# Down bias inside the first expert loop, a merge without bias in a new order of rounds, and routings in two groups

## The chip, the core and the metric

The kernel runs on one core of a Trainium2 chip (TensorE, VectorE, ScalarE, GpSimd, SyncE). The metric is the time of one execution on the device, in microseconds; lower is better. All data are float32.

## What is computed

Two layers over x of 16 batches x 128 tokens x 256 (2,048 tokens), each a gated cross attention and a gated mixture of experts:

```python
x = x + jnp.tanh(g_xattn[0]) * _L0_xattn_ref(_layernorm(x, axis=-1), L0_xattn_k, fside_S2_0, ctx_2048, ctx_2048, 8)
x = x + jnp.tanh(g_ffn[0]) * _L0_ffn_ref(_layernorm(x, axis=-1), L0_ffn_gate_w, ...)
x = x + jnp.tanh(g_xattn[1]) * _L1_xattn_ref(_layernorm(x, axis=-1), ctx_2048, mask_BxS2_bk0)
x = x + jnp.tanh(g_ffn[1]) * _L1_ffn_ref(_layernorm(x, axis=-1), L1_ffn_gate_weight, ...)
```

The first mixture takes 4 of 32 experts by the highest logits and has biases, that of the down projection among them:

```python
topk_logits, topk_idx = jax.lax.top_k(logits, K)
topk_weight = jax.nn.softmax(topk_logits.astype(jnp.float32), axis=-1)
outs = jax.lax.ragged_dot(activated, w_down, group_sizes) + b_down[gid]
y = jnp.sum(outs * topk_weight[..., None], axis=1).astype(x.dtype)
```

The second takes 8 of 32 by softmax probabilities, keeps those up to a cumulated share of 0.8, and has no bias.

## The kernel before

Each engine has a program of its own, and they meet by semaphores; nothing reorders them, so the order in which an engine's code stands is the order in which it works. Tokens lie in 16 tiles of 128 (`NT`); a pair is two tiles (`NQ` = 8 pairs). `bank0` to `bank7` are the PSUM banks.

1. *First attention*: a long convolution over 16 groups; its end are normalised tiles in `kept`.
2. *First routing*, `prepare(0)`. TensorE transposes the normalised tiles (`all_transposes`, L948) and multiplies them by the router (`logits`, L962); ScalarE and VectorE take turns to copy the transposes (VectorE: L1351). Then VectorE runs `parameters` (a reduction over the mask, L1209, and small constants), adds the router's bias, finds the highest values per tile (`v.max`, L1375), marks them (`match_replace`, L1397), builds the 0/1 mask of chosen experts (L1400), and from its totals (TensorE L973, VectorE L1411) a table of tiles by expert. TensorE keeps itself busy with products of ones (`keep_warm`, L889) while it waits.
3. *First expert loop*, `experts(0)`, in steps of two tiles of one expert each, as a pipeline by lags: at step V an engine works on pair V - lag. TensorE: `find_rows` lag 1 (L1018), `x_turn` 3 (L1027), `gate_up` 4 (bias L1050 from the one-hot weights `sel`, then L1052), `h_turn` 5 (L1060), `down` 6 (L1074). VectorE: `mark` 0, `index` 1, `first_half` 4 (clipping, L1525), `weigh` 6 (L1557), `second_half` 4. ScalarE: copies of transposes 3 and 5, `sigmoid` 4 (L788), `keep_weights` 2 (L776), in which it also writes `sel` (L781). GpSimd: two gathers (L582) at lag 1 and two scatters of weighted results to `y_table` (L595) at lag 6. The first 8 steps and the last ones are written out, the rest is a hardware loop with two steps to a body. The down bias is left out here.
4. *Merge stage*: `y_table` holds the four results of each token; SyncE reads them back pair by pair (L365), and the second attention's context into `memory` (L369). TensorE turns the combine weights `cw` (L1114), ScalarE copies them (L824), and TensorE's `bias` multiplies them by `down_b` (L1122). Then the second attention and the second router's logits run in rounds; `pairs(w, (part, lag), ...)` gives each engine its parts of round w, in the order written:

```python
# GpSimd
pairs(w, (sum_rows(2), -1), (sum_rows(1), -1), (scales(1), 0), (scales(2), 2), (sum_rows(0), -1))
# ScalarE
pairs(w, (turned_attn, 2), (first, 1), (turned_route, 3), (turned_x, 1), (second, 2), (exponent, 1))
# TensorE
pairs(w, (turn_attn, 2), (turn_route, 3), (readout, 2), (turn_x, 1), (route, 3), (scores, 1), (bias, -1))
# VectorE
pairs(w, (add_rows, 0), (add_readout, 2), (mask_scores, 1))
```

   GpSimd's `sum_rows` adds the four results in three adds (L629); `scales(1)` and `scales(2)` (L637 to L640) work out the scales of the two normalisations from the moments that VectorE takes after `add_rows` (L1596, L1599) and after `add_readout` (L1621, the residual add of the attention). ScalarE's `first` and `second` (both L835) normalise with them; `turned_attn` (L854) and `turned_x` (L842) copy transposes; TensorE's `scores` is L1141, `readout` L1157; VectorE's `mask_scores` is L1635 to L1641.
5. *Second routing*, `prepare(1)`: as the first, with a softmax (its first reduction is L1367, ScalarE's exponential L743) and the cut at 0.8 (seven running additions and ten other small operations) between maxima and marking.
6. *Second expert loop*, `experts(1)`, and the last sum and store.

## Time and profile before

| | us |
|---|---|
| three timed runs | 775.06, 775.36, 776.37 (median 775.36) |
| the profiled execution | 774.35, its span 772.6 |
| busy: TensorE / VectorE / ScalarE / GpSimd | 608.2 / 506.0 / 241.1 / 506.9 |
| first attention, to about | 131 |
| first routing | 131 to 184 |
| first expert loop with its start and end, 40 steps | 184 to 411 |
| merge stage with the second attention | 411 to 506 |
| second routing | 506 to 537 |
| second expert loop | 537 to 757 |
| last sum and store | 757 to 773 |

The span is what the profile covers. Starts are microseconds from its start. A row of the order of time gives start, length, engine, line of the kernel, operation, output and inputs, and a count; in brackets how long the engine had been idle and who ended that. The length of a pipelined TensorE product is longer than the distance to the next one, so distances between starts are the better measure there.

### The profile page before, as it was taken

To read this page: it belongs to the slowest core of one execution; us is meant where nothing else is said; L and a number is where in the kernel's file an instruction comes from. 1 tells how busy PE (TensorE), PEld (TensorE's weight loads), DVE (VectorE), ACT (ScalarE), POOL (GpSimd) and SP (SyncE) were. 2 spreads that over 40 slices of the span, in tenths; PEclk is the share of its full clock that TensorE was granted. 3 is DMA by queue.
4 is the path that set the end of the run, shared out by engine and by line. 5 is a ranking of instruction groups with operands and counts; after the bars stand their busy time and mean duration, and the time that the engine had idled before them with its cause. 6 is when DMAs were issued, how large, how long until landed. Compare 5 with 4: busy or idle time off the path is not lost.

```text
span 772.6 us, 13938 instructions
## 1 busy us (share of the span) xinstructions
PE 608.2 (79%) x3096; PEld 465.4 (60%) x3097; DVE 506.0 (65%) x1523; ACT 241.1 (31%) x785; POOL 506.9 (66%) x497
## 2 busy tenths in 40 slices
PE   4989999676877788787774776677999999999920
PEld 1444554643766666666652555534799888888820
DVE  5999998596777877878851566266556555555212
ACT  4441120140533334334321454302343333333200
POOL 5889996043677777777764986102468888888750
PEclk9999999898999999999986599568999999999985
DMA  8990003553232322222327933741244444444448
GB/s 280 398 382 0 1 10 154 152 147 79 76 103 76 96 74 82 82 83 90 96 84 297 401 138 126 243 112 38 63 76 77 79 81 80 72 78 74 74 45 326
DMA packets 49522, 96.98 MB, mean 126 GB/s; under 512 B 16964, under 2 KB 38085, under 8 KB 47184
## 3 DMA queue, kind: packets, MB, share of 16 engines
q1 hardware_dynamic: 30256, 62.35, 23.2%
q0 software_dynamic: 19200, 34.21, 20.1%
q8 instruction: 14, 0.23, 0.1%
q14 instruction: 20, 0.16, 0.1%
q10 hardware_dynamic: 32, 0.02, 0.0%
HBM read 71.65 MB, written 32.01 MB: 134 GB/s over the span
## 4 chain that ended last, share of the span: by engine, by line
DVE 25%; PE 19%; issue 19%; POOL 14%; DMA 13%; DVEq 5%; ACT 3%; SPq 1%; POOLq 0%; ACTq 0%
DMA acc<-X,idx_y 5%; PE bank L1043 4%; DVE scratch L1557 3%; DVEq L302 2%; POOL X L582 2%; DMA X<-table,idx_x 2%; POOL fold L514 2%; PE bank L1069 2%; POOL acc L598 2%; DVE xn L1508 2%; DVE found L1511 2%; POOL X L507 2%; PE bank L1052 2%; DVE vT L1535 1%; DMA wts<-y_table 1%
## 5 line engine op out<-in xcount | busy, mean ns | idle before, releaser
L598 POOL DMA_INDIRECT acc<-X,idx_y x60 | 95.5, 1592 | 25.1 <-issue 13.1
L582 POOL DMA_INDIRECT scratch<-table,idx_x x80 | 83.7, 1046 | 32.4 <-issue 22.1
L595 POOL DMA_INDIRECT y_table<-scratch,idx_y x80 | 80.6, 1008 | 28.0 <-issue 16.5
L902 PE MATMUL bank<-scratch,toep 128*128 128x512 f32 x192 | 88.7, 608 | 5.2 <-POOL scratch L498 2.5
L1043 PE MATMUL bank<-wts,scratch 128*128 x480 | 85.0, 330 | 2.2 <-issue 1.6
L1052 PE MATMUL bank<-wts,scratch 128*128 x320 | 81.9, 384 | 0.0
L582 POOL DMA_INDIRECT X<-table,idx_x x60 | 62.8, 1046 | 28.7 <-issue 14.9
L1043 PEld LDWEIGHTS bank<-wts,scratch 128*128 128x128 f32 x480 | 77.3, 190 | 7.0 <-issue 6.9
L902 PEld LDWEIGHTS bank<-scratch,toep 128*128 128x128 f32 x192 | 34.9, 193 | 48.3 <-issue 34.0
L1052 PEld LDWEIGHTS bank<-wts,scratch 128*128 128x128 f32 x320 | 55.9, 193 | 5.6
L1069 PE MATMUL bank<-wts,scratch 96*128 x240 | 56.7, 379 | 0.2 <-issue 0.2
L1018 PE MATMUL bank<-big,toep 128*128 x160 | 27.9, 297 | 28.3 <-DVE scratch L1516 18.3
L788 ACT ACTIVATE vT<-fold 128x256 f32<-128x256 f32 x40 | 16.7, 416 | 106.2 <-DVE fold L1525 106.2
L1557 DVE TENSOR_SCALAR X<-bank,X 128x256 f32<-128x256 f32 x60 | 26.3, 480 | 34.1 <-PE bank L1069 34.1
L1018 PEld LDWEIGHTS bank<-big,toep 128*128 128x128 f32 x160 | 21.2, 189 | 43.1 <-issue 43.0
L1069 PEld LDWEIGHTS bank<-wts,scratch 96*128 96x128 f32 x240 | 43.2, 190 | 5.2 <-issue 0.4
L776 ACT ACTIVATE X<-X (+1 forms) x120 | 24.6, 205 | 68.8 <-DMA X<-table,idx_x 67.1
L1497 DVE TENSOR_SCALAR toep<-iota_f,base,starts 16x128 f32<-16x128 f32 x80 | 26.5, 391 | 27.3 <-issue 27.3
L1074 PE MATMUL bank<-wts,mixed 128*128 x160 | 42.3, 389 | 0.0
L1298 DVE TENSOR_TENSOR prod<-bank,cols 128x512 f32<-128x512 f32 x64 | 40.9, 679 | 0.3 <-PE bank L902 0.3
L1013 PEld LDWEIGHTS bank<-big,scratch 128*128 128x128 f32 x240 | 32.1, 196 | 11.0 <-issue 9.8
L1013 PE MATMUL bank<-big,scratch 128*128 x240 | 33.2, 282 | 6.4 <-DVE scratch L1492 5.2
(258 smaller groups left out, 1353.5 us busy)
## 6 DMA issues: line engine op xcount, KB each, us to landing
wts<-in_experts SPq DMA_DIRECT2D x4, 3072.0 KB, 20.5
wts<-in_experts SPq DMA_DIRECT2D x4, 2560.0 KB, 9.4
wts<-y_table SPq DMA_DIRECT2D x8, 1024.0 KB, 13.0
table<-big SPq DMA_DIRECT2D x8, 512.0 KB, 3.1
cols<-in_ctx_cols SPq DMA_DIRECT2D x4, 512.0 KB, 8.4
big<-in_ctx_rows SPq DMA_DIRECT2D x4, 512.0 KB, 9.3
wts<-rev SPq DMA_DIRECT2D x4, 512.0 KB, 10.2
acc<-no_row SPq DMA_DIRECT2D x1, 2048.0 KB
```

Source lines behind the costliest of these rows:

```text
L582: g.indirect_dma_start(out=xt[:, p, t, :], out_offset=None, in_=table[m], in_offset=bass.IndirectOffsetOnAxis(ap=idx_x[:, p, t:t + 1], axi ...
L595: g.indirect_dma_start(out=y_table, out_offset=to, in_=y[:, p, t, :], in_offset=None, bounds_check=end, oob_is_err=False).then_inc(s[f"sc{ ...
L598: g.indirect_dma_start(out=acc[t], out_offset=to, in_=y[:, p, t, :], in_offset=None, bounds_check=end, oob_is_err=False, compute_op=ALU.add)\
L902: mm = t_.matmul(bank[n][:, :], toep[:, p, (lh - k) * P:(lh - k + 1) * P], kv[:, p, k, half * 512:(half + 1) * 512], start=(k == 0), stop= ...
L1013: mm = t_.matmul(bank[1][:, t * WT:(t + 1) * WT], marks_2[:, p, t, u, :], big[:, ds(e[n] * WT, WT)], start=(u == 0), stop=(u == 1))
L1018: mm = t_.matmul(bank[1][:, t * WT:(t + 1) * WT], marks[:, p, t, :], big[:, ds(e[t] * WT, WT)], start=True, stop=True)
L1043: mm = t_.matmul(bank[2 + p][:, t * 2 * P:t * 2 * P + 2 * I], xT_2[:, p, t * KB + k, u, :], wts[:, ds(e[n] * width + k * 2 * I, 2 * I)], s ...
L1052: mm = t_.matmul(dst, xT[:, p, (t * KB + k) * P:(t * KB + k + 1) * P], wts[:, ds(e[t] * width + k * 2 * I, 2 * I)], start=False, stop=(k = ...
L1069: mm = t_.matmul(bank[6 + p][:, t * D:(t + 1) * D], hT_2[0:I, p, t, u, :], wts[0:I, ds(e[n] * width + 4 * I, D)], start=(u == 0), stop=(u ...
L1074: mm = t_.matmul(bank[6 + p][:, t * D:(t + 1) * D], hT[0:I, p, t, :], wts[0:I, ds(e[t] * width + 4 * I, D)], start=True, stop=True)
L1298: v.tensor_tensor(prod[:, lh, half * 512:(half + 1) * 512].rearrange("p (n j) -> p n j", j=G), bank[n][:, :].rearrange("p (n j) -> p n j", ...
L1557: last = v.tensor_scalar(y[:, p, t, :], bank[6 + p][:, t * D:(t + 1) * D], wt_rows[:, ds(2 * v_ + t, 1)], None, ALU.mult)
```

## The change

- *Down bias*: `down_b` moves into `down_pair` (two halves of 256 columns, the second zero), in a rounded and a remainder row per expert. In the first loop `down_bias` puts it into the bank ahead of the down products, at lag 5, and the down products add to it. `sel` is written by a part of its own, `select`, at lag 3.
- *Merge*: no turned weights, no `bias`; `sum_rows` is one add of 1,024 elements, `add_rows` adds two halves. Each engine has a new order of parts. Half of the context is loaded before the first expert loop's end, into `prod`; the 0/1 rows of the home positions are built after round 1.
- *Routings*: in the first, the mask's reduction and the constants stand between copies, and the choice of experts runs for tiles 0 to 7 and then 8 to 15. In the second, for 12 tiles and then 4.

```diff
@@ TensorE, first expert loop
-                                       wts[0:I, ds(e[t] * width + 4 * I, D)], start=True, stop=True)
+                                       wts[0:I, ds(e[t] * width + 4 * I, D)], start=False, stop=(t == 1))
...
+                def down_bias(v, p):
+                    if isinstance(v, int) and v == 0:
+                        pe.wait_ge(s_down, 2)
+                    wait(pe, s["y"], v - 1)
+                    t_.matmul(bank[6 + p][:, :], sel[:, p, 0, :], down_pair[:, :, :], start=True, stop=False)
+                    mm = t_.matmul(bank[6 + p][:, D:2 * D], sel[:, p, 1, :], down_b[:, :], start=False, stop=False)
+                    mm.then_inc(s["db"], 1)
...
+                    if m == 0 and due(v, over, 5):
+                        down_bias(v - 5, 1 - p)
                     if due(v, over, 5):
                         h_turn(v - 5, 1 - p)
@@ ScalarE, first expert loop
-                    if m == 0:
-                        wait(act, s["gu"], v - 1)
-                        for t in range(2):
-                            last = a.activation(sel[:, p, t, :], eye2[:, ds(e[t], 1)].to_broadcast([P, P]), ACT.Copy)
-                        last.then_inc(s["sel"], 1)
+                def select(v, p):
+                    e = experts_of(ACTIVATION, v)
+                    wait(act, s["db"], v - 1)
+                    for t in range(2):
+                        last = a.activation(sel[:, p, t, :], eye2[:, ds(e[t], 1)].to_broadcast([P, P]), ACT.Copy)
+                    last.then_inc(s["sel"], 1)
...
                     if due(v, over, 2):
                         keep_weights(v - 2, p)
+                    if m == 0 and due(v, over, 3):
+                        select(v - 3, 1 - p)
@@ merge stage: GpSimd
-                pairs(w, (sum_rows(2), -1), (sum_rows(1), -1), (scales(1), 0), (scales(2), 2), (sum_rows(0), -1))
+                pairs(w, (scales(1), 0), (sum_rows, -1), (scales(2), 2))
@@ ScalarE
-                pairs(w, (turned_attn, 2), (first, 1), (turned_route, 3), (turned_x, 1), (second, 2), (exponent, 1))
+                if w == NQ + 2:
+                    second(NQ - 1, 1)
+                    act.wait_ge(N[1]["e0"], 1)
+                    a.activation(lg[:, 0:NT - 4, :], lg[:, 0:NT - 4, :], ACT.Exp).then_inc(N[1]["e1"], 1)
+                    turned_route(NQ - 1, 1)
+                    continue
+                pairs(w, (second, 3), (turned_attn, 2), (first, 1), (turned_x, 1), (turned_route, 3), (exponent, 1))
@@ TensorE
-            for w in range(-1, NQ + 3):
-                pairs(w, (turn_attn, 2), (turn_route, 3), (readout, 2), (turn_x, 1), (route, 3), (scores, 1), (bias, -1))
+            for w in range(NQ + 3):
+                pairs(w, (turn_attn, 2), (readout, 2), (turn_x, 1), (turn_route, 3), (scores, 1), (route, 3))
@@ VectorE
-                pairs(w, (add_rows, 0), (add_readout, 2), (mask_scores, 1))
+                pairs(w, (add_rows, 0), (mask_scores, 1), (add_readout, 2))
@@ routings, VectorE
+                if m == 0:
+                    first, second = slice(0, NT // 2), slice(NT // 2, NT)
+                    turned(1)
+                    validity()
+                    turned(3)
+                    parameters()
+                    turned(5)
+                    v.memset(routed[:, :, NE:], NONE[m])
+                    biased(0)
+                    turned(7)
+                    link(v.memset(top[:, first, K:8], NONE[m]))
+                    take(first)
+                    biased(1)
...
+                    for of in (slice(0, NT - 4), slice(NT - 4, NT)):
+                        probabilities(of)
+                        highest(of)
+                        keep_to_threshold(of)
+                        take(of)
```

`turned(n)` is the copy of a pair's transposes, `biased` adds the router's bias and finds the maxima, `take` marks.

Three places show how instructions move. `[waits ...]` names the semaphores that an instruction waits for; `ISA` and `TENSOR_LOAD` of `tab_i` read expert numbers into registers.

ScalarE in the body of the first expert loop, from the copy of the hidden rows (`mixed`) on, before:

```order
L799 ACTIVATE mixed<-bank 128x256 [waits M0_dn]
L302 ISA
L302 TENSOR_LOAD tab_i
L771 ISA
L776 ISA [waits M0_ld0]
L776 ACTIVATE scratch<-scratch 128x2
L776 ISA
L776 ACTIVATE scratch<-scratch 128x2
L781 ISA [waits M0_gu]
L781 ACTIVATE sel<-eye 128x128
L781 ISA
```

And now:

```order
L301 ISA
L301 TENSOR_LOAD tab_i
L771 ISA
L776 ISA [waits M0_ld0]
L776 ACTIVATE scratch<-scratch 128x2
L776 ISA
L776 ACTIVATE scratch<-scratch 128x2
L301 ISA
L301 TENSOR_LOAD tab_i
L784 ISA [waits M0_db]
L784 ACTIVATE sel<-eye 128x128
L784 ISA
```

`sel` (L781, now L784) is written after a second read of expert numbers, for the pair before the one of `keep_weights` (L776), and waits for `down_bias` (`M0_db`) where it waited for the gate products.

ScalarE in a full round of the merge stage, before:

```order
L854 ACTIVATE scratch<-bank 128x256 [waits C_ro,C_at]
L835 ACTIVATE toep<-X,shift,rstd 128x256 [waits C_tr,C_r1]
L835 ACTIVATE toep<-X,shift,rstd 128x256
L860 ACTIVATE scratch<-bank 128x512 [waits N1_l,N1_tr]
L842 ACTIVATE scratch<-bank 128x512 [waits C_s,C_tr]
L835 ACTIVATE big<-X,shift,rstd 128x256 [waits C_r2]
L835 ACTIVATE big<-X,shift,rstd 128x256
L848 ACTIVATE scratch,psum_row<-scratch,smax 128x128 [waits C_sb]
L848 ACTIVATE scratch,psum_row<-scratch,smax 128x128
```

And now:

```order
L834 ACTIVATE big<-X,shift,rstd 128x256 [waits C_r2]
L834 ACTIVATE big<-X,shift,rstd 128x256
L853 ACTIVATE scratch<-bank 128x256 [waits C_ro,C_at]
L834 ACTIVATE toep<-X,shift,rstd 128x256 [waits C_tr,C_r1]
L834 ACTIVATE toep<-X,shift,rstd 128x256
L841 ACTIVATE scratch<-bank 128x512 [waits C_s,C_tr]
L859 ACTIVATE scratch<-bank 128x512 [waits N1_l,N1_tr]
L847 ACTIVATE scratch,psum_row<-scratch,smax 128x128 [waits C_sb]
L847 ACTIVATE scratch,psum_row<-scratch,smax 128x128
```

The second normalisation (`big`, released by `C_r2`) stood ahead of the exponential (L848) and stands at the head of the round, a pair later.

VectorE in a full round, behind the moments of the merged rows, before:

```order
L1615 RECIPROCAL rinv<-psum_row 128x2 [waits C_e]
L1616 TENSOR_TENSOR rinv<-rinv,valid_t 128x2 [waits s_chain]
L1621 SCALAR_TENSOR_TENSOR X<-bank,rinv,X 128x256 [waits C_ro,s_chain]
L1621 SCALAR_TENSOR_TENSOR X<-bank,rinv,X 128x256
L1605 BN_STATS stats<-X 128x6 [waits C_x]
L1605 BN_STATS stats<-X 128x6
L1608 BN_AGGR mv<-stats 128x2 [waits s_chain]
L1608 BN_AGGR mv<-stats 128x2
L1635 SCALAR_TENSOR_TENSOR scratch<-mask_u,bank 128x256 [waits C_at,C_s]
L1639 TENSOR_REDUCE smax<-scratch 128x2 [waits C_sb]
L1641 TENSOR_SCALAR smax<-smax 128x2 [waits C_sb]
```

And now:

```order
L1665 SCALAR_TENSOR_TENSOR scratch<-mask_u,bank 128x256 [waits C_at,C_s]
L1669 TENSOR_REDUCE smax<-scratch 128x2 [waits C_sb]
L1671 TENSOR_SCALAR smax<-smax 128x2 [waits C_sb]
L1645 RECIPROCAL rinv<-psum_row 128x2 [waits C_e]
L1646 TENSOR_TENSOR rinv<-rinv,valid_t 128x2 [waits s_chain]
L1651 SCALAR_TENSOR_TENSOR X<-bank,rinv,X 128x256 [waits C_ro,s_chain]
L1651 SCALAR_TENSOR_TENSOR X<-bank,rinv,X 128x256
L1635 BN_STATS stats<-X 128x6 [waits C_x]
L1635 BN_STATS stats<-X 128x6
L1638 BN_AGGR mv<-stats 128x2 [waits s_chain]
L1638 BN_AGGR mv<-stats 128x2
```

The masking of the scores (`C_s`) stood behind the residual add of the attention (L1621, now L1651) and stands ahead of it.

## Rows read from the trace of the kernel before

**Rows 1.** Order of time, TensorE: the search for rows, first and last of 28.

```profile
231.71 0.61 PE L1018 MATMUL bank<-big,toep 128*128 x4
...
379.31 0.71 PE L1018 MATMUL bank<-big,toep 128*128 x4
```

**Rows 2.** Page, costliest groups: count | busy, mean ns of one | idle before, releaser.

```profile
L595 POOL DMA_INDIRECT y_table<-scratch,idx_y x80 | 80.6, 1008 | 28.0 <-issue 16.5
```

**Rows 3.** Order of time, a step and a half of the first expert loop.

```profile
305.86 0.87 DVE L1557 TENSOR_SCALAR scratch<-bank,scratch 128x256 f32<-128x256 f32 x2
...
307.07 0.36 PE L1050 MATMUL bank<-in_bp,sel 128*128 128x256 f32 x1
...
309.11 0.38 PE L1060 MATMUL bank<-ident,skipv 128*128 128x128 f32 x2
...
309.33 1.03 PE L1074 MATMUL bank<-wts,mixed 128*128 x4
...
310.74 0.42 DVE L1525 TENSOR_SCALAR fold<-bank 128x256 f32<-128x256 f32 x1
...
312.26 0.35 ACT L776 ACTIVATE scratch<-scratch  x2 [0.37 <-issue]
...
312.35 0.36 PE L1050 MATMUL bank<-in_bp,sel 128*128 128x256 f32 x1
...
312.51 0.51 ACT L781 ACTIVATE sel<-eye 128x128 fp32r x2
```

**Rows 4.** Order of time, merge stage: first and last residual add, and one warm round.

```profile
436.80 0.88 DVE L1621 SCALAR_TENSOR_TENSOR X<-bank,rinv,X 128x256 f32<-128x256 f32 x2 [1.00 <-PE bank L1157]
...
451.04 0.38 ACT L854 ACTIVATE scratch<-bank 128x256 f32<-128x256 f32 x1 [0.53 <-PE bank L1149]
...
451.32 1.08 ACT L835 ACTIVATE xn<-X,shift,rstd 128x256 f32<-128x256 f32 x2
...
452.72 0.88 DVE L1621 SCALAR_TENSOR_TENSOR X<-bank,rinv,X 128x256 f32<-128x256 f32 x2 [0.77 <-PE bank L1157]
...
453.86 1.14 PE L1141 MATMUL bank<-cols,scratch 128*128 128x128 f32 x8
...
454.90 0.22 POOL L637 TENSOR_SCALAR var_e<-mv 128x2 f32<-128x2 f32 x1
...
455.04 0.42 DVE L1635 SCALAR_TENSOR_TENSOR scratch<-mask_u,bank 128x256 f32<-128x256 uint8 x1 [0.37 <-PE bank L1141]
...
455.95 0.17 DVE L1641 TENSOR_SCALAR smax<-smax 128x2 f32<-128x2 f32 x1
...
456.55 1.09 ACT L835 ACTIVATE big<-X,shift,rstd 128x256 f32<-128x256 f32 x2 [2.80 <-POOL shift L640]
...
496.95 0.88 DVE L1621 SCALAR_TENSOR_TENSOR X<-bank,rinv,X 128x256 f32<-128x256 f32 x2 [3.01 <-PE bank L1157]
```

**Rows 5.** Windows: PE, PEld, DVE, ACT, POOL busy (count), PEclk, DMA share, GB/s.

```profile
434.00:508.00 74.00, 52.31 (x251) 41.96 (x251) 40.79 (x124) 33.26 (x82) 40.74 (x71) 0.75 0.56 199
```

**Rows 6.** Order of time, the score products of a late round.

```profile
489.46 2.06 PE L1141 MATMUL bank<-cols,scratch 128*128 128x128 f32 x8
```

**Rows 7.** Chain that ended last, first routing: start, us, engine, output, line.

```profile
153.70 2.20 DVE valid L1209
157.72 1.60 DVE top L1375 x16
159.54 2.81 DVE scratch L1397 x17
```

**Rows 8.** Order of time, first routing: TensorE's warming products, VectorE's reduction of the totals.

```profile
154.75 6.17 PE L889 MATMUL bank<-ones 128*128 128x512 f32 x14
...
165.70 0.68 DVE L1411 TENSOR_REDUCE n_e<-bank 128x32 f32<-128x512 f32 x1
```

**Rows 9.** Order of time, VectorE in the second routing: first reduction and mask.

```profile
505.66 0.63 DVE L1367 TENSOR_REDUCE row<-bank 128x16 f32<-128x512 f32 x1
...
517.52 0.69 DVE L1400 TENSOR_TENSOR skipv<-scratch 128x512 f32<-128x512 f32 x1
```

More of the change, by code:

```diff
@@ L127, in bass_flamingo_gated_two_layers_kernel @@
         in_bp = sb("in_bp", [P, 2 * P], fp32r)
[L128 removed]
+        down_pair = sb("down_pair", [P, 2, D], fp32r)
+        down_b, no_row = down_pair[:, 0, :], down_pair[:, 1, :].bitcast(fp32)
         top = sb("top", [P, NT, 8])
@@ L340, in experts @@
                 if m == 0:
+                    for n in range(2):
+                        sp.dma_start(down_raw[n * NE:(n + 1) * NE, :], down_bias0).then_inc(s_par2, 16)
                     moved = x_moved.rearrange("(t i b) d -> b i t d", t=NT, i=G)
@@ L1110, in _ @@
             experts(0)
-            for t in range(NT):
-                c, n = divmod(t, TPC)
-                mm = t_.matmul(bank[c][0:NE, n * P:(n + 1) * P], cw[:, t * NE:(t + 1) * NE], ident[:, :], start=True, stop=True)
-                if n == TPC - 1:
-                    mm.then_inc(N[0]["cwp"], 1)
-            pe.wait_ge(N[0]["cwt"], NCH)
-            def bias(q, p):
-                wait(pe, C["add"], q)
-                for j in range(2):
-                    mm = t_.matmul(bank[1][:, j * D:(j + 1) * D], lgT_all[:, (2 * q + j) * P:(2 * q + j + 1) * P], down_b[:, :],
-                                   start=True, stop=True)
-                mm.then_inc(C["bd"], 1)
             def turn_x(q, p):
@@ L1357, in prepare, with probabilities @@
-                values = routed[:, :, 0:NE]
-                v.memset(routed[:, :, NE:], NONE[m])
-                if m == 0:
-                    for c in range(NCH):
+                values = routed[:, :, 0:NE]
+                def probabilities(of):
+                    count = of.stop - of.start
+                    logits = bank[0 if of.start == 0 else 1][:, of.start * NE:of.stop * NE].rearrange("p (t e) -> p t e", t=count)
+                    dve.wait_ge(s["l"], of.stop // 2)
+                    over = lambda a, k: a[:, of].unsqueeze(2).to_broadcast([P, count, k])
+                    link(v.tensor_reduce(row1[:, of], logits, AX.X, ALU.max))
+                    v.tensor_tensor(lg[:, of, :], logits, over(row1, NE), ALU.subtract).then_inc(s["e0"], 1)
+                    dve.wait_ge(s["e1"], 1 if of.start == 0 else 2)
+                    link(v.tensor_reduce(row1[:, of], lg[:, of, :], AX.X, ALU.add))
+                    link(v.reciprocal(row2[:, of], row1[:, of]))
+                    link(v.tensor_tensor(values[:, of, :], lg[:, of, :], over(row2, NE), ALU.mult))
@@ new lines, in highest, with keep_to_threshold @@
+                def highest(of):
+                    for t in range(of.start, of.stop):
+                        last = v.max(top[:, t, :], routed[:, t, 0:NE])
+                    link(last)
+                def keep_to_threshold(of):
+                    count = of.stop - of.start
+                    link(v.tensor_reduce(row1[:, of], top[:, of, :], AX.X, ALU.add))
+                    link(v.tensor_scalar(row1[:, of], row1[:, of], 1e-12, None, ALU.max))
+                    link(v.reciprocal(row2[:, of], row1[:, of]))
+                    link(v.tensor_tensor(tcum[:, of, :], top[:, of, :], row2[:, of].unsqueeze(2).to_broadcast([P, count, K]),
+                                         ALU.mult))
+                    for k in range(1, K):
+                        link(v.tensor_tensor(tcum[:, of, k], tcum[:, of, k], tcum[:, of, k - 1], ALU.add))
+                    v.memset(act_k[:, of, 0:1], 1.0)
+                    link(v.tensor_scalar(act_k[:, of, 1:K], tcum[:, of, 0:K - 1], THRESHOLD, None, ALU.is_lt))
+                    link(v.tensor_tensor(top[:, of, :], top[:, of, :], act_k[:, of, :], ALU.mult))
+                    link(v.scalar_tensor_tensor(out=top[:, of, :], in0=act_k[:, of, :], scalar=NONE[m], in1=top[:, of, :],
+                                                op0=ALU.add, op1=ALU.add))
@@ new lines, in take, with turned, biased @@
+                def take(of):
+                    for t in range(of.start, of.stop):
+                        last = v.match_replace(taken[:, t, :], top[:, t, :], routed[:, t, :], GONE[m])
+                    link(last)
+                def turned(n):
+                    dve.wait_ge(s["tr"], n + 1)
+                    v.tensor_copy(xT_all[:, :, 2 * n * P:2 * (n + 1) * P],
+                                  bank[4 + n % 4][:, :].rearrange("p (k n) -> p k n", k=KB)).then_inc(s["xv"], 1)
+                def biased(n):
+                    dve.wait_ge(s["l"], n + 1)
+                    for c in range(2 * n, 2 * n + 2):
@@ L1396, in prepare @@
-                for t in range(NT):
-                    last = v.match_replace(taken[:, t, :], top[:, t, :], routed[:, t, :], GONE[m])
-                link(last)
+                    highest(slice(n * NT // 2, (n + 1) * NT // 2))
+                if m == 0:
+                    first, second = slice(0, NT // 2), slice(NT // 2, NT)
[10 more added lines that the diff above has]
+                    biased(1)
+                    link(v.memset(top[:, second, K:8], NONE[m]))
+                    take(second)
+                else:
+                    v.memset(routed[:, :, NE:], NONE[m])
+                    for of in (slice(0, NT - 4), slice(NT - 4, NT)):
[3 more added lines that the diff above has]
+                        take(of)
@@ L1563, in step @@
                         mark(v_, p)
+                    if m == 0 and isinstance(v_, int) and v_ == 2 and not over:
+                        dve.wait_ge(s_down, 1)
+                        v.tensor_tensor(down_b[NE:2 * NE, :], down_raw[NE:2 * NE, :], down_b[NE:2 * NE, :].bitcast(fp32),
+                                        ALU.subtract).then_inc(s_down, 1)
                     if due(v_, over, 1):
```

119 lines of the change are left out of this document (39 added, 80 removed).

## The prediction

> **What bounds the kernel now.** I first read the loop of the first expert layer in the order of time, then the rounds of the merge stage, then the two routings, looking in each for what ended the last wait.
>
> In the expert loop every second step begins with TensorE's search for rows: the first of these rows starts at 231.71, the last at 379.31, 28 steps on, so two steps take 147.6 / 14 = 10.54 us [rows 1]. Three engines are near that pace. VectorE goes from its weighing at 305.86 to its next clipping at 310.74 without a pause (4.88 us, the long one of the two ways around, with the loop's branch in it) [rows 3]. GpSimd issues two gathers and two scatters a step; a scatter takes 1.008 us and 28.0 / 80 = 0.35 us before it, so four make 5.4 us [rows 2]. TensorE is less tight: its last down product ends at 310.36, 1.1 us before VectorE, by its pace, would take it (305.86 + 5.6 = 311.5) [rows 3]. ScalarE writes the one-hot weights (L781) a whole step ahead of need: its write at 312.51 serves the gate products after those at 312.35 [rows 3].
>
> In the merge stage eight pairs of batches go through a chain over all engines. The residual add of the attention (L1621) starts at 436.80 for the first pair and at 496.95 for the last: 60.15 us for seven rounds, 8.6 each [rows 4]. TensorE's clock stands at its lower level (1.2 of 2.4 GHz) for a part of this stage: the same score products take 1.14 us at 453.86 and 2.06 at 489.46; the mean granted clock of 434 to 508 is 0.75 [rows 5, 6]. The order in which each engine takes its parts of a round decides the pace, so I walk it below.
>
> **The change, part by part.**
>
> *First routing.* VectorE no longer reduces the mask (2.20 us) and builds constants behind the last copy but in the gaps between copies, and the first eight tiles are chosen while TensorE still works. Now the copy ends at 153.70 and the mask of chosen experts starts at 159.54 + 2.81 = 162.35 [rows 7]. After: 8 match operations (half of 2.81: 1.4) to 155.2, two of four bias adds (0.4, an estimate out of the 1.82 us between 155.90 and 157.72), 8 maxima (half of 1.60: 0.8), 8 more matches (1.4), a memset: 157.9, which is 4.4 us earlier. But TensorE's warming products fill 154.75 to 160.92 and stand ahead of the totals; the totals take some 1.1 us (an estimate: two of that run's fourteen passes, 6.17 / 14 = 0.44 each, and 0.2 to hand over), so the reduction that now starts at 165.70 can start at 162.1 [rows 8]. **Gain 3.6 us**, bounds 2 and 4.4. The two new loads of the down bias and the move of x behind them are queue time on SyncE that ends before the routing does.
>
> *Expert loop.* Removed: nothing. Added on TensorE per step: a product of 512 columns and one of 256 (fp32r), ahead of the transposes of the hidden rows. Ten passes of 256 columns (two bias, eight gate) take 307.07 to 309.11, 0.204 us each [rows 3], so the pair costs 3 x 0.204 = 0.6 us. The Trainium skill's page "TensorE: Matmul & The Clock Gate", section "Wait — 56ns, not 53.3ns?", gives N / 2.4 GHz + 2.5 ns, hence 0.33 us for the pair; the row for 256 columns is twice that rule, and by the rule the sum below would be about 5 us less.
> The greater cost is a wait. The one-hot weights of pair v are now written at lag 3, behind the gathered weights of pair v + 1, and are needed at lag 4, in TensorE's very next step. By today's times they would be ready at 312.51 + 0.51 = 313.02, where TensorE wants them at 312.35 [rows 3]; and the selection now reads its expert numbers again, for which I take the 0.37 us that stand idle before the row at 312.26. Behind TensorE's wait are both gate products, the new pair, the transposes and the down products; VectorE's weighing waits for those. That closes a ring over two steps: weighing to clipping 4.88; clipping to the gathered weights 310.74 to 312.26, 1.52; to the end of the one-hots 0.76; second read of the numbers 0.37; gate products 2.04; new pair 0.6; transposes and down products 309.11 to 310.36, 1.25; two hand-overs, 0.1. Sum **11.5 us** where 10.54 is measured: 1.0 more. The 80 scatters mean 40 steps; the first six run before the ring is full, so 17 rings: **+16 us**. Lower bound: if the ring has slack that I don't see, TensorE's own time rises by 1.2 us per two steps, which the 1.1 us per step free before the weighing can take up: 0 to 2. Upper: a pair of 0.85 and a number read of 0.6 us, 17 x 1.44 = +25. A gain has no source here.
> The memory load of 1 MB now runs beside the first gathers, and VectorE has one small subtraction in its third step: **+1 us** (0 to 3).
>
> *Merge.* Gone: 16 small products and four ScalarE copies (they end beside the load of the rows), 16 bias products, GpSimd's three adds of 512 per pair become one of 1024. Two VectorE adds stay two. None of this is on the ring that the new order makes, so it is priced at nothing; its cover is the ring's own waits. What counts is the order. In ScalarE's round the second normalisation (now of pair w - 3) stands first; in VectorE's the masking of the scores stands ahead of the residual add. The normalisation needs GpSimd's scales, these the residual add of the round before. The ring, from rows of one warm round [rows 4]: second normalisation 1.09; attention copy 451.04 to 451.32, 0.28; first normalisation, transposes, copy to the score products 451.32 to 453.86, 2.54; scores to mask 455.04, 1.18; mask, maximum, scale to 455.95 + 0.17, 1.08; two tiny operations 2 x 0.17; residual add with its moments to GpSimd 452.72 to 454.90, 2.18; GpSimd's scales to the normalisation 456.55, 1.65. Sum **10.3 us**. In the order of before masking and residual add are on separate parts of a round, and so a round was shorter. At the low clock the scores cost 0.92 more (2.06 less 1.14) and what precedes them about as much again: 12.2. TensorE's work is less per round than now and its idle time longer, so I don't count on the high level: 11.5. Six rounds and a last one without scores (2.18 + 1.65 + 1.09 + 451.04 to 452.72, 1.68 = 6.6): 6 x 11.5 + 6.6 = 75.6, against 60.15: **+15 us**, bounds +8 (all high) and +21 (all low). The first pair's rows arrive as now and lose GpSimd's wait for the second pair's, but its scores then stand behind the new order; the residual add of the first pair stays near 436.80 (-2 to +2).
>
> *Second routing.* Now 20.57 us pass from the last residual add at 496.95 to the mask at 517.52, 11.86 of them in VectorE's choice from 505.66 on [rows 9]. After, VectorE starts with 12 tiles once the moments are done (2.0), waits some 1.4 for ScalarE's exponential, and pays about 15 operations of 0.2 us twice: 2.0 + 1.4 + 11.9 + 3.3 + 0.5 for the second exponential = 19.1. **Gain 1.5 us** (0 to 4).
>
> **Sum.** -3.6 + 16 + 1 + 15 - 1.5 = +27 us on the profiled execution's own 774.35, hence 801.8; the median of the runs shown, 775.36, stands 1.0 higher: **803 us**.
>
> **Rivals.**
> - *Only the merge ring closes.* For it: TensorE ends 1.1 us before the weighing and ScalarE idles for much of a step. Then the loop costs 2 instead of 16: 789.
> - *Only the loop's ring closes.* The merge's rounds already average 8.6, some at the low clock; if engines slip against each other so that the normalisation never waits, rounds stay there: 803 - 15 = 788.
> - *Faster.* GpSimd's three adds are what sets a merge round today, and the ring is none, because the scales of a pair are ready before ScalarE comes to it. It decides if the eight terms above sum below 8.6. Rounds then fall by the 1.7 us or so that two adds fewer save, 7 x 1.7 = 12; with the routings' 5.1 and a loop at +2: 775.4 - 12 - 5.1 + 2 = 760. Against it: the normalisation at 456.55 starts 1.65 after GpSimd's release at 454.90, so it is released by it, not late [rows 4].
> - *Nothing.* The routings' 5 us cancel a small cost of both stages: 775. The change does what it says: the order of instructions shows all three parts.
>
> **Chances.** Both rings 0.70; merge ring alone 0.12; loop's ring alone 0.08; other sums on the slower side 0.02; no change 0.02; faster 0.06. A measurement of this kernel tells 0.2% (1.6 us) from nothing. Slower by more than that 0.92, within 0.02, faster 0.06. The range takes in both one-ring cases at their cheap side and the loop's and merge's upper bounds in part: 784 to 818.
>
> **What would show it.** Loop: ScalarE's selection releases TensorE's bias product (L1050 of now) in most steps, and two steps take 11.3 to 11.8 us. Merge: the residual adds 10 to 12 us apart, ScalarE's second normalisation waiting for GpSimd at the head of each round, TensorE's clock low for over half of it. First routing: the totals' reduction near 162. Rounds of under 9 us or a loop of 10.6 would prove the ring concerned wrong.

## The result and the profile after

The changed kernel takes 817.75 us (median of four runs, 816.98 to 818.08), the kernel before 775.87 (775.06 to 776.99): ratio 1.0537, interval 1.0519 to 1.0556. It is 42 us slower where 27 were forecast. The profiled execution of the changed kernel has a span of 815.2 us, 42.6 more than that of before.

Cutting both spans at the same five instructions shows where they lie. Counted are the last pass of the first attention's convolution (starts at 120.42 before, 122.40 after), TensorE's first and last search for rows, and the first and last residual add:

| | before | after | difference |
|---|---|---|---|
| to the last convolution pass | 120.42 | 122.40 | +2.0 |
| to the first search | 63.79 | 58.87 | -4.9 |
| first to last search (expert loop) | 195.10 | 216.48 | +21.4 |
| to the first residual add | 57.49 | 59.34 | +1.9 |
| first to last residual add (merge rounds) | 60.15 | 80.91 | +20.8 |
| to the end | 275.65 | 277.2 | +1.5 |

The first line is mostly scatter of the start: little differs there but the order of some loads, and in the twelve profiled executions of the experiments below the same pass begins anywhere between 120.19 and 122.28 us. Read with it, the second line is a gain of 2.9 us: the first search starts at 181.27 in place of 184.21.

**The expert loop.** In order of time, two of TensorE's searches, again 28 steps apart (the 11th and the 39th; [rows 1] shows the 12th and the 40th):

```profile
230.30 0.71 PE L1023 MATMUL bank<-big,toep 128*128 x4 [1.01 <-issue]
...
392.67 0.71 PE L1023 MATMUL bank<-big,toep 128*128 x4 [0.94 <-issue]
```

28 steps in 162.37 us: 11.60 for two steps. [rows 1] give 10.54; the 28 steps from the 11th search of before take 149.22 us, 10.66 for two. The ring of the prediction can be walked once around, from one write of the one-hot weights (L784) to that two steps later:

```profile
311.93 0.51 ACT L784 ACTIVATE sel<-eye 128x128 fp32r x2 [0.51 <-issue]
...
312.54 0.36 PE L1055 MATMUL bank<-in_bp,sel 128*128 128x256 f32 x1 [0.19 <-issue]
...
314.41 0.59 PE L1088 MATMUL bank<-down_pair,sel 128*128 128x512 f32 x1
...
314.96 0.38 PE L1065 MATMUL bank<-ident,skipv 128*128 128x128 f32 x2
...
316.37 0.88 DVE L1584 TENSOR_SCALAR scratch<-bank,scratch 128x256 f32<-128x256 f32 x2 [0.64 <-PE bank L1079]
...
318.01 0.36 PE L1055 MATMUL bank<-in_bp,sel 128*128 128x256 f32 x1 [0.93 <-ACT sel L784]
...
321.30 0.42 DVE L1552 TENSOR_SCALAR fold<-bank 128x256 f32<-128x256 f32 x1
...
322.08 0.36 ACT L802 ACTIVATE mixed<-bank 128x256 f32<-128x256 f32 x1
...
322.73 0.35 ACT L776 ACTIVATE scratch<-scratch  x2 [0.28 <-issue]
...
323.58 0.51 ACT L784 ACTIVATE sel<-eye 128x128 fp32r x2 [0.51 <-issue]
```

One-hots to gate products 0.61, gate products to bias pair 1.87, pair to transposes 0.55, transposes to VectorE's weighing 1.41 (VectorE waits 0.64 us there, where the row at 305.86 in [rows 3] shows no wait), weighing to clipping 4.93, clipping to the gathered weights 1.43, and 0.85 to the next one-hots: 11.65. One line of the page adds up all steps: TensorE's gate bias products and what ended the idle time before them:

```profile
L1055 PE MATMUL bank<-in_bp,sel 128*128 128x256 f32 x80 | 33.0, 413 | 26.4 <-ACT sel L784 19.0
```

The one-hots end the wait in 19 of the 40 steps, about once around the ring of two steps, and account for 19.0 of the 26.4 us; the prediction had said "in most steps".

**The merge rounds.** VectorE's residual adds, the second and third (they answer to L1621 in [rows 4]):

```profile
469.15 0.88 DVE L1651 SCALAR_TENSOR_TENSOR X<-bank,rinv,X 128x256 f32<-128x256 f32 x2
...
481.82 0.88 DVE L1651 SCALAR_TENSOR_TENSOR X<-bank,rinv,X 128x256 f32<-128x256 f32 x2
```

From first to seventh they take 73.6 us, 12.3 each, and the last round 7.3. One round, the longest of the six, again walked around the ring:

```profile
481.82 0.88 DVE L1651 SCALAR_TENSOR_TENSOR X<-bank,rinv,X 128x256 f32<-128x256 f32 x2
...
483.69 0.66 DVE L1628 TENSOR_TENSOR X<-X,wts 128x512 f32<-128x512 f32 x1
483.87 0.56 POOL L633 TENSOR_SCALAR var_e<-mv 128x2 f32<-128x2 f32 x1 [6.30 <-DVE mv L1638]
484.38 0.69 DVE L1629 TENSOR_TENSOR X<-X,wts 128x512 f32<-128x512 f32 x1
484.51 1.13 POOL L634 TENSOR_TENSOR rstd<-var_e,minus_half 128x2 f32<-128x2 f32 x1
...
486.27 1.09 ACT L834 ACTIVATE big<-X,shift,rstd 128x256 f32<-128x256 f32 x2 [3.84 <-POOL shift L636]
...
486.62 0.71 POOL L634 TENSOR_TENSOR rstd<-var_e,minus_half 128x2 f32<-128x2 f32 x1
...
487.69 2.07 PE L1159 MATMUL bank<-prod,scratch 128*128 128x256 f32 x4 [4.76 <-ACT scratch L853]
...
491.30 2.07 PE L1143 MATMUL bank<-cols,scratch 128*128 128x128 f32 x8
...
493.41 0.42 DVE L1665 SCALAR_TENSOR_TENSOR scratch<-mask_u,bank 128x256 f32<-128x256 uint8 x1 [7.26 <-PE bank L1143]
...
494.79 0.88 DVE L1651 SCALAR_TENSOR_TENSOR X<-bank,rinv,X 128x256 f32<-128x256 f32 x2
```

VectorE has nothing for 7.26 us, ScalarE for 3.84, TensorE for 4.76, GpSimd for 6.30: each waits for the next one around. The windows view of this stage (columns as in [rows 5]) shows TensorE busy for 41 of 81 us and its clock at 0.67. [rows 5] has 0.75 for a stretch that takes in more than the rounds; the same cut of the kernel before, first to last residual add, has 0.79. Now and before:

```profile
457.00:538.00 81.00, 41.48 (x188) 34.14 (x189) 32.17 (x105) 28.55 (x73) 30.16 (x52) 0.67 0.38 136
```

```profile
437.00:497.00 60.00, 43.58 (x225) 35.89 (x223) 35.38 (x108) 29.58 (x75) 36.44 (x65) 0.79 0.55 197
```

**The routings.** The totals' reduction of the first now starts at 163.06, in [rows 8] at 165.70. Against the last convolution pass that is 40.66 and 45.28 us. In the second, mask after last residual add: 557.58 - 538.00 = 19.58, before 20.57 [rows 9].

### The profile page after: what moved, and what is told of

It is laid out like the page before. It is cut to its first block, busy times and chain, and to the rows that moved or that the text cites. A ratio compares the mean times of both kernels' runs of the same rounds, so it can differ in the third digit from the quotient of the medians.

```text
span 815.2 us, 13983 instructions
## 1 busy us (share of the span) xinstructions
PE 614.7 (75%) x3112; PEld 475.0 (58%) x3113; DVE 508.7 (62%) x1545; ACT 243.7 (30%) x783; POOL 499.1 (61%) x481
## 4 chain that ended last, share of the span: by engine, by line
PE 47%; issue 14%; DVE 13%; DMA 10%; POOL 7%; ACT 4%; ACTq 3%; DVEq 1%; SPq 0%; POOLq 0%
PE bank L1057 8%; PE bank L907 7%; PE bank L1048 6%; PE bank L1074 4%; DMA acc<-X,idx_y 3%; DMA X<-table,idx_x 3%; PE bank L1079 2%; PE bank L1032 2%; PE bank L1055 2%; PE bank L1159 2%; ACTq L301 2%; PE bank L1018 2%; PE bank L1143 1%; PE bank L1023 1%; DMA scratch<-acc 1%
## 5 line engine op out<-in xcount | busy, mean ns | idle before, releaser
L583 POOL DMA_INDIRECT scratch<-table,idx_x x80 | 86.4, 1080 | 43.8 <-DVE idx_x L1541 20.5
L599 POOL DMA_INDIRECT acc<-X,idx_y x60 | 95.5, 1592 | 26.6 <-issue 11.5
L1055 PE MATMUL bank<-in_bp,sel 128*128 128x256 f32 x80 | 33.0, 413 | 26.4 <-ACT sel L784 19.0
L776 ACT ACTIVATE X<-X (+1 forms) x120 | 24.6, 205 | 71.0 <-DMA X<-table,idx_x 69.0
L1584 DVE TENSOR_SCALAR scratch<-bank,scratch 128x256 f32<-128x256 f32 x80 | 35.0, 479 | 15.5 <-PE bank L1079 15.1
L633 POOL TENSOR_SCALAR var_e<-mv 128x2 f32<-128x2 f32 x16 | 5.2, 327 | 58.6 <-DVE mv L1638 58.2
L1023 PE MATMUL bank<-big,toep 128*128 x160 | 26.4, 287 | 18.4 <-issue 16.2
## 6 DMA issues: line engine op xcount, KB each, us to landing
wts<-rev SPq DMA_DIRECT2D x4, 512.0 KB, 10.3
```

The source lines that it names most:

```text
L583: g.indirect_dma_start(out=xt[:, p, t, :], out_offset=None, in_=table[m], in_offset=bass.IndirectOffsetOnAxis(ap=idx_x[:, p, t:t + 1], axi ...
L599: g.indirect_dma_start(out=acc[t], out_offset=to, in_=y[:, p, t, :], in_offset=None, bounds_check=end, oob_is_err=False, compute_op=ALU.add)\
L1023: mm = t_.matmul(bank[1][:, t * WT:(t + 1) * WT], marks[:, p, t, :], big[:, ds(e[t] * WT, WT)], start=True, stop=True)
L1055: t_.matmul(dst, sel[:, p, t, :], in_bp[:, :], start=True, stop=False)
L1584: last = v.tensor_scalar(y[:, p, t, :], bank[6 + p][:, t * D:(t + 1) * D], wt_rows[:, ds(2 * v_ + t, 1)], None, ALU.mult)
```

## The experiments

Each is the changed kernel with one or more edits; those of 8 and 9 build on the last kernel of 7. Two theories stood at first: the two rings of the prediction, and against them that TensorE's low clock (merge) and its longer work (loop) set the pace.

**1. VectorE's order in the merge.**

```diff
-                pairs(w, (add_rows, 0), (mask_scores, 1), (add_readout, 2))
+                pairs(w, (add_rows, 0), (add_readout, 2), (mask_scores, 1))
```

> The changed kernel with one edit: in the merge stage VectorE takes the residual add ahead of the masking again. Theory (a ring through all engines, closed by VectorE taking the residual add behind the masking, sets the 12.3 us between residual adds): the ring falls apart into residual add, GpSimd's scales, second normalisation, attention copy, readout; rounds come to 7.2 us at the high clock and 9.7 at the low one, 8.7 in the mean, so some 22 us less than the changed kernel, 796. Rival (TensorE's low clock sets the pace, the order of VectorE does not matter): rounds stay near 12, and the time near 817.

792.41 us (ratio to before 1.0209, 1.0171 to 1.0248): 25 less than the changed kernel. The residual adds go from 454.22 to 515.13, 60.9 us in place of 80.9, a round 8.7. The clock did not rise with it:

```profile
454.00:515.00 61.00, 44.07 (x195) 36.93 (x196) 34.19 (x108) 28.23 (x74) 31.62 (x57) 0.67 0.51 185
```

So the order alone made the rounds long. The edit also brought the first residual add forward, from 59.3 to 55.3 us behind the last search, since it stands ahead of the masking of the next pair.

**2. ScalarE's order in the merge.**

```diff
-                pairs(w, (second, 3), (turned_attn, 2), (first, 1), (turned_x, 1), (turned_route, 3), (exponent, 1))
+                pairs(w, (turned_attn, 2), (first, 1), (turned_x, 1), (second, 3), (turned_route, 3), (exponent, 1))
```

> The changed kernel with one edit: in the merge stage ScalarE takes the second normalisation behind the copy for the score products instead of at the head of its round (VectorE's order as changed). Theory: the same ring is opened at its other end; what is left is second normalisation, route transposes, scores, mask, residual add, scales: 8.1 us at the high clock, 11.1 at the low one, so 9.5 in the mean for six rounds and a short last one, some 19 us less than the changed kernel, 799. Rival (only VectorE's order matters): rounds stay near 12, 817.

798.74 us (1.0306, 1.0275 to 1.0337), 19 less. The residual adds take 63.2 us: 9.9 for each full round and 4.0 for the last. The same ring, opened at its other end.

**3. All orders of before.** The three `pairs` lines of ScalarE, TensorE and VectorE as before, the second normalisation at lag 2. GpSimd keeps its new order.

> The changed kernel with all orders of the merge rounds on TensorE, ScalarE and VectorE as before (the sum of rows stays one add, and there is no bias). Theory: rounds as before or somewhat shorter, 7.8 to 10.6 us, 8.6 in the mean; 21 us less than the changed kernel, 797. Rival (the new sum of rows and the missing bias products, which let the clock fall, are what makes rounds long): rounds over 10, above 805.

799.3 us (1.0297, 1.0263 to 1.0331): 18 less where 21 were expected. The residual adds take 66.9 us, 9.6 a round where 8.6 was expected, and the kernel before needs 60.15 with the same orders on these three engines, three adds on GpSimd and 16 bias products more. One difference that shows is the clock:

```profile
455.00:522.00 67.00, 41.13 (x198) 36.26 (x199) 36.46 (x111) 29.04 (x75) 32.42 (x57) 0.68 0.49 180
```

TensorE had less to do and its clock stood lower, 0.68 in place of 0.79. Here the rival may have a part. The clock alone does not set the round, though: the kernel of experiment 1 had 0.67 and took 60.9 us.

**4. One-hot weights ahead of the gathered weights.**

```diff
-                    if due(v, over, 2):
-                        keep_weights(v - 2, p)
                     if m == 0 and due(v, over, 3):
                         select(v - 3, 1 - p)
+                    if due(v, over, 2):
+                        keep_weights(v - 2, p)
```

> The changed kernel with one edit: in the first expert loop ScalarE writes the one-hot weights ahead of the gathered weights of the next pair, so that their wait for the gather and their 0.35 us leave the ring. Theory (the wait for the one-hot weights sets the pace): two steps take 0.5 to 0.7 us less than 11.60, 11.0, and 17 of them 10 us less: 808. Rival (TensorE's longer work or GpSimd's four transfers set the pace): 11.6 stays, 817.

798.06 us (1.0285, 1.0251 to 1.0319), 20 less: twice what was expected. From first to last search the loop takes 200.57 us in place of 216.48, so 15.9 of it lie there, where 10 were expected. Searches at 229.67 and 378.27 give 10.61 for two steps, the pace of before (10.66 over the same steps). One piece of ScalarE shows why the expectation was small:

```profile
314.15 0.36 ACT L802 ACTIVATE mixed<-bank 128x256 f32<-128x256 f32 x1
...
314.64 0.51 ACT L784 ACTIVATE sel<-eye 128x128 fp32r x2
...
315.61 0.35 ACT L776 ACTIVATE scratch<-scratch  x2 [0.47 <-issue]
```

Copy to one-hots is 0.49, where the changed kernel had 322.08 to 323.58, 1.50. The 1.0 us consists of the 0.35 us operation and the gaps ahead of both (0.28 and 0.51): the second reading of expert numbers cost more than its operation, and behind the copy it no longer shows.

**5. The one-hot weights written twice,** at lag 2 for the gate products as before, at lag 3 into a second tile for the down bias (`select` writes `sel_d`, `down_bias` reads it). To make room, another small tile (`frev`) moves into memory that it shares.

> The changed kernel with the one-hot weights written twice: for the gate products at lag 2 as before, into their own tile, and a second copy at lag 3 for the down bias. TensorE keeps the bias pair. Theory (only the late one-hot weights close the ring; TensorE's 0.6 us more per step fit into its slack): two steps 10.55 to 10.7 us as before, the loop 14 to 17 us shorter than in the changed kernel, 801. Rival (the bias pair on TensorE costs by itself): 10.9 or more for two steps, 807.

795.69 us (1.0246, 1.0204 to 1.0287), 22 less. Searches at 226.78 and 374.71: 10.57 for two steps, no more than before the change, with the bias pair in place. TensorE's longer work per step costs nothing that shows once the gate products don't wait for late one-hots.

**6. Without the bias pair.** Both products of `down_bias` are gone, and the down bias is left out of the result; the late one-hots stay, but their write now waits for the gate products, as before the change, since `down_bias` no longer releases it.

> The changed kernel without the two down bias products of each step (the down bias is left out of the result); the one-hot weights stay where the change put them. Theory: the pair is a term of the ring through the one-hot weights, so two steps go from 11.60 to about 10.9 us, and 17 of them to 11 us less: 807. Rival (the pair lies beside other work even in the ring): 11.6 stays, 817. Rival (the pair alone made the loop slow): 10.54, 801.

823.12 us, slower than the changed kernel, and no theory had that. The stages explain it. The loop: searches at 232.03 and 390.63, 11.33 for two steps, 0.27 less than with the pair. The rest: without the bias x differs, the second routing chooses otherwise, and the second expert loop has more to do. Its scatters, here and in the changed kernel:

```profile
L599 POOL DMA_INDIRECT acc<-X,idx_y x64 | 102.5, 1602 | 24.6 <-issue 13.0
```

```profile
L599 POOL DMA_INDIRECT acc<-X,idx_y x60 | 95.5, 1592 | 26.6 <-issue 11.5
```

64 in place of 60, two steps more. So the total says nothing of the pair, and only the loop can be read. There the pair costs 0.27 and not the 0.6 to 0.7 that I expected. From gate products to transposes is 2.42 us with it (312.54 to 314.96, above) and 2.06 without:

```profile
317.89 0.36 PE L1055 MATMUL bank<-in_bp,sel 128*128 128x256 f32 x1 [1.30 <-ACT sel L784]
...
319.95 0.38 PE L1065 MATMUL bank<-ident,skipv 128*128 128x128 f32 x2
```

So 0.36 by these rows. The 0.33 that the rule of the Trainium skill's page "TensorE: Matmul & The Clock Gate", section "Wait — 56ns, not 53.3ns?", gave in the prediction is nearer than the 0.6 that I took from the mean distance of ten passes; the trace agrees with that rule.

**7. Both repairs, and the place of the bias loads.** First the edits of 1 and 4 together, then also the two loads of the down bias behind SyncE's move of x.

> The changed kernel with both repairs: one-hot weights ahead of the gathered weights (loop), residual add ahead of the masking (merge). Theory: the two rings are separate and their prices add: 817.8 - 25.3 - 19.7 = 772.8, within 0.5% of the kernel before on the faster side. Rival (a faster loop meets a merge that waits for its loads of rows anyway): 776 or more.

> As the run with both orders, and the two small loads of the down bias stand behind the move of x in SyncE's queue instead of ahead of it. Theory (they delay the move of x and with it the last table store that the first gather waits for): the first gather starts 1 to 2 us earlier, 771.5. Rival (the 1.5 us of queue time are hidden): as the run with both orders, within 0.5 us.

773.01 us (0.9958, 0.9932 to 0.9984) and 770.07 (0.9922, 0.9893 to 0.9951). The prices of the rings add up: 772.8 was expected. For the second, the mechanism missed. Counted from the last convolution pass, the last table store did land earlier (GpSimd's memset behind it starts at 59.8 us in place of 60.9), but the first gather starts at 63.7 in place of 63.9: it then waits for VectorE's row numbers. The two sets of runs overlap (766.46 to 775.0, 767.5 to 772.78), so nothing is shown for this edit.

**8. The first routing as before,** in the kernel of 7 with late loads.

> As the run with both orders and the late bias load, with the first routing as before: mask reduction and constants behind the last copy, and all sixteen tiles chosen together. Theory (the move brings 4.6 us up to the totals' reduction, but the last table store swallows half of it ahead of the first gather): the reduction starts 4.6 us later counted from the last convolution pass, the first gathered rows arrive 2.2 us later, 772.3. Rival (all of it reaches the end): 774.7. Rival (none does): 770.

775.71 us (0.9986, 0.9959 to 1.0013). In the profiled execution, counted from the last convolution pass, the reduction starts 3.8 us later (45.68 against 41.93) and the first gather 3.3 (66.99 against 63.71), the first gathered rows are turned 3.1 later (74.11 against 70.97), but the fifth search starts only 0.9 later and the first residual add 1.4: of the advance most is lost between the first turned rows and the fifth search. Why stays open. The medians differ by 5.6. The two kernels were timed on different chips, on which the kernel before took 776.43 and 774.91 us, so 1.5 of it may be the chip. Another part goes with the clock: five runs of this kernel with a mean granted clock of 0.923 or more took 770.2 to 772.1 us, seven with 0.915 or less 775.7 to 779.2. Runs of like clock of the two kernels differ by 2 to 5.5 us, the chips included. A share of the routing's gain reaches the end; how much stays open.

**9. Idle products for the clock.** Experiment 3 had shown a low clock with short work. Bank 1 has 384 free columns in the merge.

```diff
+            def warm(q, p):
+                wide = ones[:, :].unsqueeze(1).to_broadcast([P, 3, P])
+                for _ in range(2):
+                    t_.matmul(bank[1][:, 0:3 * P].rearrange("p (c n) -> p c n", c=3), ones[:, :], wide, start=True, stop=True)
...
-                pairs(w, (turn_attn, 2), (readout, 2), (turn_x, 1), (turn_route, 3), (scores, 1), (route, 3))
+                pairs(w, (turn_attn, 2), (warm_one, 2), (readout, 2), (turn_x, 1), (turn_route, 3), (scores, 1), (route, 3), (warm, 2))
```

The first kernel has only the two at the end of a round (`warm`), the second also the one behind the transposes (`warm_one`).

> As the run with both orders and the late bias load, with two idle products of 384 columns on TensorE at the end of each merge round (into an unused part of a bank). Theory (TensorE's low clock, 0.67 in the merge where the kernel before had 0.79, is what keeps rounds at 8.5 instead of 7.2): the clock rises towards 0.8, rounds fall to 7.8, 766. Rival (the products lie in the way of the next transposes and the clock does not rise): rounds 8.5 to 9, 770 to 774.

> As the run before, with one more idle product of 384 columns between the transposes of the scores and the readout, where TensorE idled 0.8 us. Theory: the clock rises further than with two, rounds 7.2 to 7.8, 764 to 766. Rival: each such product costs what it takes, 0.3 us a round, 772 to 776.

767.13 us (0.9874, 0.9847 to 0.9901) and 763.08 (0.9839, 0.981 to 0.9869). Both came out near the theory (766, and 764 to 766). The last kernel is the fastest of all, 13 us less than the kernel before on the same chip, and its interval of the ratio lies below that of the kernel without idle products (0.9893 to 0.9951). The merge of the kernel of 7 with late loads, and that with three idle products:

```profile
437.00:497.00 60.00, 41.98 (x197) 34.72 (x198) 34.16 (x108) 28.08 (x73) 31.31 (x56) 0.70 0.51 184
```

```profile
436.00:489.00 53.00, 46.46 (x239) 32.54 (x240) 33.43 (x107) 27.88 (x74) 32.12 (x56) 0.93 0.53 197
```

The clock goes from 0.70 to 0.93 and the eight residual adds from 59.9 to 53.2 us. Useless work in TensorE's gaps gave back 6.7 us in this pair of executions. The clock also moves without it: the kernel of experiment 8, which has no idle products and the same merge, had 0.77 and 56.4 us in its profiled execution, 3.1 more than with them. The readouts show where the time went: with three idle products all from the third on take 1.13 us, without them five of eight take 2.07. An idle product costs more than was expected: it runs as two passes, and two products take 1.45 us at the high clock, where nothing waited for them. The Trainium skill's page "TensorE: Matmul & The Clock Gate", section "HAM oscillation — how this bites in real kernels", describes a kernel whose TensorE waits again and again and loses its clock by it; the trace agrees.

**10. The same idle products under the orders of the change.**

> The changed kernel, orders untouched, with the three idle products per merge round of the fastest run so far. Theory (the ring of rows at the high clock is 10.3 us, with 0.7 to 0.8 for GpSimd's slower scales 11.0, and TensorE's low clock added the rest of the measured 12.3): the clock rises to 0.85 or more, the six full rounds come to 10.7 to 11.2 us, 6 x 1.3 = 8 us less than the changed kernel, 810. Rival (the clock stays low because TensorE waits in this ring whatever it does beside it): 12.3 or more, 818 to 822. Rival (the clock was all of it, the order costs nothing): rounds of 7 to 8 us, 788.

816.0 us (1.0537, 1.0507 to 1.0567): nothing. The clock rises to 0.79, yet the six rounds take 12.2 us each as without:

```profile
457.00:538.00 81.00, 53.39 (x228) 39.92 (x228) 32.40 (x106) 27.98 (x71) 30.18 (x52) 0.79 0.38 133
```

In order of time, a readout of the same kernel:

```profile
487.74 2.07 PE L1159 MATMUL bank<-prod,scratch 128*128 128x256 f32 x4 [4.10 <-ACT scratch L853]
```

My theory (10.7 to 11.2) fell, and so did the one that the clock was all of it. TensorE still stands idle for 4.1 us ahead of a readout, and of the eight readouts five take the 2.07 us of the low clock. In the mean of the six rounds the way to the scores fell from 5.03 to 4.77 us and that from the scores to the mask rose from 1.54 to 1.76: the products raised the mean clock, not that of the products that the ring goes through.

## Why the prediction was right, and where it missed

*The mechanism, both rings: right.* 11.6 us for two steps of the loop (forecast 11.5) and residual adds over 10 us apart are what it named, though 12.3 lies just beyond its 10 to 12, and the waits stand where it put them. Experiments 1, 2, 4 and 5 open one of the rings each, and most of the time returns. The sizes came out 15 us short in all, for the reasons below; the written sum is also off by 0.5 (774.35 + 27 is 801.35, not 801.8).

*Merge, +15 forecast, +20.8 measured: the mis-sized term.* The sum of rows was 10.3 at the high clock and 12.2 at the low one, and I took 11.5 as a mean of both. Measured are 12.3. In us, as priced from the rows of before, as the mean of the six rounds, and in the round quoted above:

| | priced | mean | quoted |
|---|---|---|---|
| residual add to GpSimd's scales | 2.18 | 2.04 | 2.05 |
| scales to second normalisation | 1.65 | 2.28 | 2.40 |
| to the scores | 3.91 | 5.03 | 5.03 |
| scores to mask | 1.18 | 1.54 | 2.11 |
| mask to residual add | 1.42 | 1.38 | 1.38 |
| sum | 10.3 | 12.3 | 12.97 |

The path to the scores is longer because the readout, which stands ahead of the transposes, was at the low clock (2.07 or 2.08 us, at the high one 1.13) in all eight rounds; in the quoted round the transposes were too (1.06 in place of 0.66). The scores were at the low clock for a part only: 2.11 to the mask in this round, about 1.8 in two others, 1.19 in three. So the low clock came to 1.5 us a round, where 11.5 had left 1.2 for it and the bound of 12.2 had 1.8. The term that the sum lacked is the scales: in five of the six rounds they take 2.40 to 2.42, because GpSimd's two small operations run beside VectorE's adds of rows (0.56 and 1.13 us in place of 0.22 and 0.71); in the sixth, where VectorE has no rows left to add, they take 1.64, as before. The last round took 7.3 where 6.6 was priced.

*Loop, +16 and +1 for its start forecast, +21.4 measured.* The pace was right: 28 steps cost 13.2 more. The count was not: I let the ring work from the seventh step on and gave the start 1 us, but the first ten steps alone take 7.2 more (49.03 against 41.79). 2.7 of these pass before the first gathered rows are turned (10.0 us behind the first search in place of 7.3). The load of 1 MB is the likely cause: in the changed kernel and all twelve variants these rows are turned 0.2 to 0.7 us after it has landed; no run without it shows this. The other 4.5 are the ring, at work while the pipeline fills: the six steps from the fifth search on take 29.7 us before, 34.2 in the changed kernel, 31.2 with the edit of experiment 4 and 30.0 with that of 5. The step that failed is "the first six run before the ring is full".

*The bias pair inside the ring* was put at 0.6; experiment 6 shows 0.27 to 0.36, which the sum of the ring hid, since other terms were a little short. *The cheap step,* the second reading of expert numbers at 0.37, is in truth a gap of 0.5 and, with the operation it stands behind, 1.0 us of ring.

*First routing, -3.6:* right at its own place (3.8 by experiment 8), but I carried it to the end. Most of it ends in the first four steps of the loop. I also wrote that SyncE's added loads end before the routing does; in the changed kernel GpSimd waits 6.9 us for the last table store where it waited 4.2, and the store lands at the same 182.8 as before. In the executions of experiment 7, moving the two loads brings that store forward by 1.1 us and the gather by 0.2.

*Second routing, -1.5:* 1.0 to the mask; up to the end of the kernel it is lost in the scatter (from last residual add to end 274.2 to 276.3 us in the eleven other executions that do the same work there, 275.65 before, 277.2 after).

*What was priced at nothing in the merge* (products and adds that fall away) was not nothing in one respect: experiment 3, with the old orders, is 6.8 us slower than before in these rounds at a clock of 0.68 in place of 0.79. That the missing work let the clock fall, and that the clock explains the 6.8, is argued, not shown: experiment 1, with a like clock and as little work, took 60.9.

## What to carry to other kernels

Where engines take parts of several pairs in a fixed order, walk each ring that the order closes and add its rows at the clock that its own waits will leave; here one swapped pair of parts cost 3.5 us a round. When one operation is given a second reader, ask when the later reader lets its buffer go, and put the write behind nothing that waits for a transfer. An experiment that changes data can change the amount of later work: count the instructions before reading its time.

## What the runs showed of the hardware

- GpSimd's power operation on 128 x 2 elements (L634) takes 0.71 us alone and 1.13 or 1.14 while VectorE adds 128 x 512 elements; in the changed kernel this met five of the rounds' second scales, before none. The small addition ahead of it goes from 0.22 to 0.56 and ends as VectorE's first add does (483.69 + 0.66). The Trainium skill's page "SBUF — State Buffer", section "Who interferes with whom", has VectorE and GpSimd share one pair of ports as an exclusive lock, the later one blocked until the first is done; the trace agrees.
- Adding products of about 0.7 us each, three a round, in TensorE's gaps raised the granted clock of a stage from 0.70 to 0.93 and made it 6.7 us shorter; the same products raised it from 0.67 to 0.79 and gained nothing where TensorE waited 4.1 us at a stretch. With less work and otherwise the old orders, the clock of the stage was 0.68 in place of 0.79.
- Executions of one kernel differ with that clock: 770.2 us at 0.923 and 779.2 at 0.909 for the kernel of experiment 8.
